# Masked attention on 32x32 parts of TensorE's array, with masks loaded for each tile

### What is the reference?

```python
energy = jnp.einsum('nqhd,nkhd->nhqk', q, k)
energy = jnp.where(mask == 0, jnp.float32(-1e+20), energy)
attn = jax.nn.softmax(energy / math.sqrt(EMBED), axis=3)
out = jnp.einsum('nhql,nlhd->nqhd', attn, v).reshape(N, q_len, HEADS * HEAD_DIM)
return out @ w_out.T + b_out
```

### What was edited?

- Key tiles of block 3 are 128 keys, not 124 (still 13 of them). In `scoreb` of block 3 both the mask and the score matmuls are cut into 32 x 32 parts: the strip of head h (32 rows of the array) times each 32 keys of the tile (32 columns), so 16 mask matmuls and 16 score matmuls in place of 4 and 4. The scores of block 4 and the first-pass maxima of blocks 3 and 4 are cut in the same way; block 2 stays as it was.
- A mask matmul now contracts over 32 rows, so each head's strip needs the mask's 128 key rows folded into 32 partitions. The mask is made once, stored to DRAM (`store_mask`), and loaded again for each of the 208 tiles into one of four places (`load_mask`, four DMAs).
- The step times of the model are altered (`scoreb` of block 3: 2.0 to 1.1, of block 4: 0.88 to 0.95), and both strings of order are new.

```diff
+MASKED_TILES = [(k, min(P, CTX - k)) for k in range(0, CTX, P)]
+MASK_PLACES = 4
...
-        masks = (2.0, (1, 1), 1.5, 0.55) if blk == 3 else (0.88, (4, 4), 0.88, 0.0)
+        masks = (1.1, (16, 16), 1.1, 0.0) if blk == 3 else (0.95, (16, 16), 0.95, 0.0) if blk == 4 else (0.88, (4, 4), 0.88, 0.0)
...
+            if blk == 3:
+                n = (b * GROUPS + g) * NKT + k + MASK_PLACES
+                if n < B * GROUPS * NKT:
+                    emit(on(("load_mask", n), ("tensor", unit)))
...
+                elif kind == "store_mask":
+                    for j in range(GROUP):
+                        sp.dma_start(masks[:, :, j, :].rearrange("k i n -> i k n"), maskT_sb[j * PAD:(j + 1) * PAD, :, :]).then_inc(done_sem, 16)
+                elif kind == "load_mask":
+                    n, = a
+                    for h in range(GROUP):
+                        sp.dma_start(mask_places[n % MASK_PLACES][h * PAD:(h + 1) * PAD, :, :], masks[n % NKT]).then_inc(done_sem, 16)
...
-                    for i in range(2):
+                    for i, j in product(range(2), range(P // PAD)):
                         own = slice(PAD * (2 * hp + i), PAD * (2 * hp + i + 1))
-                        last = pe.matmul(slot[:, i * BANK:i * BANK + CHUNK], queries_low(3, g)[own, q * P:(q + 1) * P],
+                        last = pe.matmul(slot[j * PAD:(j + 1) * PAD, i * BANK:i * BANK + CHUNK],
+                                         queries_low(3, g)[own, q * P + j * PAD:q * P + (j + 1) * PAD],
                                          keys_low(3, g)[own, CTX_CHUNKS[c]:CTX_CHUNKS[c] + CHUNK], start=True, stop=True)
...
+                    across = P if blk == 2 else PAD
+                    parts = [(c0, min(across, kn - c0)) for c0 in range(0, kn, across)]
                     if blk == 3:
-                        past.wait_ge(*at("vector", "mask_keys"))
-                        for h in range(2):
-                            pe.matmul(head_bank(unit, h), ident_b[0:kn, :], maskT_sb[0:kn, k, :],
-                                      start=True, stop=False)
-                    for h in range(GROUP):
-                        own = slice(PAD * h, PAD * h + PAD)
-                        if h == 2:
+                        n = (b * GROUPS + g) * NKT + k
+                        past.wait_ge(*at("dma", "load_mask", n))
+                    for first in (0, 2):
+                        if first:
                             for lane, other in plan.second_free[unit]:
                                 past.wait_ge(*at(lane, *other))
-                        last = pe.matmul(head_bank(unit, h), key_columns(blk, g, k0)[own, :],
-                                         queries_place(blk, g)[own, :], start=blk != 3 or h >= 2, stop=blk != 3 or h < 2)
-                        if h == 1:
-                            last.then_inc(tensor_done, 1)
-                    if blk == 3:
-                        for h in range(2, GROUP):
-                            last = pe.matmul(head_bank(unit, h), ident_b[0:kn, :], maskT_sb[0:kn, k, :],
-                                             start=False, stop=True)
-                    last.then_inc(tensor_done, 1)
+                        if blk == 3:
+                            for h, (c0, cn) in product(range(first, first + 2), parts):
+                                own = slice(PAD * h, PAD * h + cn)
+                                pe.matmul(head_bank(unit, h)[c0:c0 + cn, :], ident_b[own, own],
+                                          mask_places[n % MASK_PLACES][own, c0 // PAD, :], start=True, stop=False)
+                        for h, (c0, cn) in product(range(first, first + 2), parts):
+                            own = slice(PAD * h, PAD * h + PAD)
+                            last = pe.matmul(head_bank(unit, h)[c0:c0 + cn, :], key_columns(blk, g, k0)[own, c0:c0 + cn],
+                                             queries_place(blk, g)[own, :], start=blk != 3, stop=True)
+                        last.then_inc(tensor_done, 1)
```

More of the change, by code:

```diff
@@ L90, in lay_out @@
     ctx = a("ctx_1024")
-    ctx_v = np.ones((B, GROUPS, NKT * CTX_TILE, GROUP, SUMMED), np.float32)
+    ctx_v = np.ones((B, GROUPS, NKT * P, GROUP, SUMMED), np.float32)
     ctx_v[:, :, :CTX, :, :SLIM] = ctx.reshape(B, CTX, GROUPS, GROUP, SLIM).transpose(0, 2, 1, 3, 4)
-    ctx_v = ctx_v.reshape(B, GROUPS, NKT, CTX_TILE, GROUP * SUMMED).transpose(0, 1, 3, 2, 4)
+    ctx_v = ctx_v.reshape(B, GROUPS, NKT, P, GROUP * SUMMED).transpose(0, 1, 3, 2, 4)
     ctx_k = np.zeros((B, GROUPS, P, CTX), np.float32)
@@ L96, in lay_out @@
     ctx_k[:, :, STRIP] = ctx.reshape(B, CTX, GROUPS, GROUP * SLIM).transpose(0, 2, 3, 1)
+    maskT = np.zeros((NKT * P, S), np.int32)
+    maskT[:CTX] = mask.T
+    maskT = maskT.reshape(NKT, P, S).transpose(1, 0, 2)
     kw, wqkv = a("L0_ffn_kw"), a("L1_ffn_W_qkv")
@@ L101, in lay_out @@
         "ctxT": np.ascontiguousarray(ctx.transpose(0, 2, 1)),
-        "maskQ": np.ascontiguousarray(mask), "maskT": np.ascontiguousarray(mask.T),
+        "maskQ": np.ascontiguousarray(mask), "maskT": np.ascontiguousarray(maskT),
         "consts": consts,
@@ L145 @@
[L145 to L149, removed]
@@ L155 @@
-    "33354223657030303113003155113000311130030331156730031333131523435433230303016511033730031561155230037303111003"
-    "73301303115361543233364700013031115675030303113003761162733310037333113003261316437700417100011100701100111000"
-    "111744745575755555555555555656575565576557557656575657565755765657565576575766767677777777"
+    "33333332333333333333333233330030331113003033130311130003111300031333131233433230003111300031130303311330033111"
+    "30003111332343343323003033111300031033111300303311130003111334233333230034112300303311130030331133003311130003"
@@ new lines @@
+    "31112344333003033111300031033111300031333113000311133342343332300303311130003130311130003111300303311133342343"
+    "33230003113003111300031133003311130030331113323233443333000313331130003113300331113000311300311133323434234300"
+    "03130313331130030331113000311130050311133235425335343553000311330033111300031333113003033113005531115523354332"
+    "30005511130035130031333113000313331130030345325165115674333323003313003133311300037555111300031155250331300315"
+    "55311234300453365113000313331130003133311300303311300375631115542335323647000311303033115613003033776511561003"
@@ new lines @@
+    "03311330033776511163442333230030331113000313331130003110337733311303005165116243203055141333530030331303776116"
+    "10030337762611300313337730311133047320011714737334003031333113000311300313331130030331351123254755743533530005"
+    "51113000313331130030331133003311300331115523433323003033111300055111300031330133311300303311153523332434523030"
+    "33130055116423055113000551130031333113003033113651756743354330003113300331130031113000313331130030337136511567"
+    "43333223050031561133003055113003133311300035776511330033111623543333230034776113000315611552303033130037333113"
@@ new lines @@
+    "00311300551765131623345577005336114334000313331130003736113003136113000373611133377342773342373700031113003033"
+    "11300311300313331130003511133232343537755345530003133311300055113031303033155113000313330155511233543352300303"
+    "31113300305511300315611330030765115610337303765113552334534323000311130030331551130030331303111300303311155432"
+    "33343230303076511130030346113030331113003733311300016531155233533230055142305765113003033776511130003756113300"
+    "33113030337165115673433353230034116700031113000313611300303311300373674611133377423732007010111000111700071110"
@@ L158 @@
+    "001114445575755555555555555656575565576557557656575657565575756657565576575766767677777777"
 )
 TURNS_3 = (
[L162 to L165, removed]
@@ L171 @@
[L171 to L174, removed]
+    "00333333333333333333333333333333333333333133331330231333231332323313331332313323333133233213310332120121323332"
@@ new lines @@
+    "31331332313323133332133231332313333213323233331331323313323133231332332313133023133231332313323133233233101323"
+    "13212123120313233320133132331332313323133231332313323133231332332311320333133323133233213313321210324133213241"
+    "21333432337463134231332313323134241343473434241342334132331332314753231423314231463532453364132313245423136346"
+    "33413233133231343433532333271645331324133231323532331336313231324136353241423313321423432333637337431435423313"
+    "43143237371323132413235364132353633132313231324132353231463132346337331335323536313235363332513633364373713233"
@@ new lines @@
+    "61214213233134333734213241423413321424731432433437132431323313323734361323132353233133132413231324132353241364"
+    "13635324132341343433423313323533234136331332313323533231336142631323132353231363331434337734214243132353241364"
+    "53431323313323737343737124365132353641323132353231364132313241423331433354236314231323361423313325756335363313"
```

(51 more changed lines are left out.)

22 lines of the change are left out of this document (1 added, 21 removed).

### What does the profiler show before the change?

The page is one execution under the profiler, slowest core; times in us unless marked ns, Lnnn a source line. Parts: engine busy times, 40 slices in busy tenths (PEclk is TensorE's granted clock), DMA queues, the critical chain, the costliest instruction groups (busy, mean ns, idle before and its releaser), DMA issues.

```text
span 3414.8 us, 45075 instructions
## 1 busy us (share of the span) xinstructions
PE 3261.6 (96%) x18319; PEld 1406.2 (41%) x18335; DVE 1981.4 (58%) x4290; ACT 1437.7 (42%) x1645; POOL 954.6 (28%) x469
## 2 busy tenths in 40 slices
PE   7999999999999999999987979899999999999999
PEld 3444444444434444444433852223333333333344
DVE  4444456554655546655574038776777676766446
ACT  3433344445434454344433213454444444545533
POOL 4655555654465444646300001010000000000000
PEclk9999999999999999999988999999999999999999
DMA  3000000000000000000031511111001111000000
GB/s 151 12 13 13 28 13 13 7 12 32 7 21 12 13 28 12 21 12 7 4 113 51 156 56 23 47 55 36 16 27 33 42 31 33 27 27 16 13 19 19
DMA packets 44601, 108.31 MB, mean 32 GB/s; under 512 B 4833, under 2 KB 23913, under 8 KB 43882
## 3 DMA queue, kind: packets, MB, share of 16 engines
q1 hardware_dynamic: 39018, 90.48, 8.0%
q0 software_dynamic: 5376, 14.95, 1.9%
HBM read 95.20 MB, written 16.78 MB: 33 GB/s over the span
## 4 chain that ended last, share of the span: by engine, by line
PE 85%; DVE 6%; ACT 4%; POOL 3%; issue 1%; DMA 1%; SPq 0%; ACTq 0%; POOLq 0%; DVEq 0%
PE ring L1267 11%; PE pv L1161 10%; PE ring L1150 9%; PE pv L1289 9%; PE ring L1228 3%; PE ring L1260 3%; PE ring L1131 3%; PE ring L1122 3%; PE ring L1108 3%; PE ring L1123 3%; PE ring L1147 3%; PE ring L1109 2%; PE ring L1273 2%; ACT wide L1436 2%; PE ring L1346 2%; PE ring L1327 2%
## 5 line engine op out<-in xcount | busy, mean ns | idle before, releaser
L1533 POOL TENSOR_TENSOR wide<-wide 124x1024 f32<-124x1024 f32 (+1 forms) x341 | 803.5, 2356 | 178.7 <-ACT wide L1429 140.8
L1436 ACT ACTIVATE wide<-ring 124x1024 f32<-124x1024 f32 (+2 forms) x544 | 528.1, 1022 | 532.4 <-PE ring L1267 530.1
L1652 DVE TENSOR_REDUCE max_a<-ring 128x2 f32<-128x802 f32 x512 | 493.7, 991 | 395.7 <-PE ring L1131 395.3
L1429 ACT ACTIVATE wide<-ring 124x1024 f32<-124x1024 f32 (+1 forms) x416 | 425.3, 1027 | 438.1 <-PE ring L1150 384.5
L1680 DVE CUSTOM_DVE_ANT_0 rest<-ring,slim 128x401 bf16<-128x401 f32 x683 | 374.9, 576 | 120.7 <-PE ring L1228 114.9
L1150 PE MATMUL ring<-wide 64*124 64x512 f32 (+1 forms) x1664 | 424.7, 588 | 0.0
L1161 PE MATMUL pv<-wide 124*64 124x512 f32 (+1 forms) x1664 | 411.8, 610 | 8.2 <-ACT wide L1429 8.2
L1690 DVE TENSOR_REDUCE slim<-ring 128x2 f32<-128x1024 f32 x256 | 308.1, 1222 | 112.4 <-PE ring L1240 110.9
L1267 PE MATMUL ring<-slim 32*128 32x512 f32 x2176 | 353.3, 648 | 3.0 <-ACT wide L1436 2.7
L1503 POOL DMA_DIRECT2D slim<-in_ctx_k x16 | 8.9, 560 | 985.6 <-PE ring L1228 937.0
L1530 POOL TENSOR_TENSOR wide<-wide 124x1024 f32<-124x1024 f32 x31 | 73.0, 2356 | 599.3 <-ACT wide L1429 586.0
(11 more groups left out here) (241 smaller groups left out, 4060.1 us busy)
## 6 DMA issues: line engine op xcount, KB each, us to landing
slim<-in_ctx_k SPq DMA_DIRECT2D x16, 800.5 KB, 4.4
wide<-in_w_pair SPq DMA_DIRECT2D x32, 384.0 KB, 3.1
wide<-in_w SPq DMA_DIRECT2D x16, 512.0 KB, 4.9
wide<-in_we SPq DMA_DIRECT2D x16, 512.0 KB, 3.9
slim<-in_ctx_v SPq DMA_DIRECT2D x16, 428.2 KB
wide<-in_ctxT SPq DMA_DIRECT2D x4, 1601.0 KB, 6.6
slim<-in_ctx_k POOLq DMA_DIRECT2D x16, 400.2 KB, 4.7
wide<-padded_x SPq DMA_DIRECT2D x8, 640.0 KB, 4.9
```

What stands on the lines that cost most here:

```text
L1429: sc.activation(exps_a[0:kn, slot_of[unit], :], slot[0:kn, :], ACT.Exp, scale=WIDE ** -0.5).then_inc(scalar_done, 1)
L1436: sc.activation((exps_2 if blk == 2 else exps_34)[0:kn, first + 2 * i:first + 2 * i + 2, :].rearrange("p h n -> p (h n)"), ring_t[0:kn, ba ...
L1533: po.tensor_tensor(sums[0:kn, :], sums[0:kn, :], view, ALU.add).then_inc(pool_done, 1)
L1652: ve.reduce_max(max_a[:, :, q, c], slot.rearrange("p (h n) -> p h n", h=2)[:, :, 0:CHUNK], AX.X).then_inc(vector_done, 1)
```

### How long did it take before?

| | |
|---|---|
| time, median of 3 | 3416.82 us (3416.21 to 3418.89) |
| profiled execution, own time | 3416.62 us |
| its span | 3414.8 us |
| PE busy | 3261.6 us (96%), 18319 matmul instructions |
| DVE busy | 1981.4 us (58%) |
| ACT busy | 1437.7 us (42%) |
| granted TensorE clock, mean | 0.978 |
| DMA | 108.31 MB, mean 32 GB/s |
| the chain that ended last | PE 85%, DVE 6%, ACT 4%, POOL 3% |

### Did it help?

Run time stayed within half a per cent, down by 0.35%.

| | before | after |
|---|---|---|
| time, median of 6 | 3417.84 us | 3406.59 us (3401.69 to 3409.73) |
| ratio | | 0.9965, 95% interval 0.9955 to 0.9975 |
| profiled execution, own time | 3416.62 us | 3409.05 us |
| its span | 3414.8 us | 3407.2 us |

The kernel became 0.35% faster: 11 us, where 146 were forecast, and the time is outside the predicted range.

The account below looks back on a forecast made before the run. TensorE was taken to bound the masked attention stage. The gain was summed as 177 - 26 - 10 + 5 = 146 us, giving 3271 us, with a range of 3210 to 3345.

Parts of the forecast that it names:

- TensorE bounds the stage: Masked attention, slices 25 to 37 of 40: TensorE busy nine tenths or more, VectorE six to eight.
- A masked unit falls from 2.15 to 1.3 us: Masks and scores on 32x32 parts, all working at once: 0.85 us less in each of 208 units, 177 us.
- The first pass of maxima (`max3`), cut into eight matmuls a step, gives back 26 us: Maxima take eight matmuls instead of two; a 0.27 us step grows by 0.05, over 512 steps 26 us lost.
- The mask loads stay off the path: Masks loaded anew, 0.5 MB a unit, land in 4.9 us; four places ahead, a unit each 5.5 us.
- Gain lost to new waits, 10 us: VectorE rises to near eight tenths in masked attention; waits for maxima and exponentials take 10 us off the gain.
- New orders, 5 us gained: The new orders add 5 us of gain.
- The strongest: Four column parts of one row group don't run side by side; unit about 4.6 us, adding 500 us, ending at 3920.
- The milder rival: A unit's 96 instructions are bound by issue, at an assumed 17 ns each 1.6 us a unit; time about 3325 us.

Follow-up runs that it names:

- scores uncut: On top of all masks first, the scores of block 3 by 32x128 parts as before the change (4 matmuls, not 16): 3500.49 us.

### Why was the prediction wrong?

The changed kernel took 3406.59 us in place of 3417.84, where 3271 were forecast. The main cause: the work of TensorE on a masked unit (the masks and scores of four heads and one tile of keys) did not get shorter. The change saved 148 us on the mask matmuls and gave 106 back on the score matmuls, because in the order in which the unit issues them, masks and scores of heads 0 and 1, then masks and scores of heads 2 and 3, the 32x32 parts of the second pair of heads do not start beside those of the first; in half of the units their PSUM bank also came free late. Putting only the masks of heads 2 and 3 behind their scores brought the kernel from 3406.59 to 3352.18 us.

- **TensorE bounds the stage.** This held, though one of the slices read as nine tenths or more, the 26th, shows eight: it was busy 374 to 396 of each 400 us from 2050 to 3250 us before and 377 to 394 after.
- **A masked unit falls from 2.15 to 1.3 us.** This step failed, and it carries nearly the whole miss. It took the scores to stay at 1.07 us when cut into sixteen parts, all at work at once. (Its own terms, 1.07 for the scores and 0.27 for one mask pass, add up to 1.34 and not 1.3, a slip of 8 us.) Measured, a whole unit takes 2.20 us (median); masks and scores together went from 551.2 to 508.8 us of TensorE, 42 us in place of the 177 forecast, and the 135 us between are as much as lies between the forecast gain of 146 us and the measured 11. The masks themselves came near what was said, 221.7 to 73.7 us. The scores rose from 329.5 to 435.1.
- **Why the scores rose.** With all sixteen masks ahead of the sixteen scores, the same matmuls took 1.26 us a unit and the scores 311.2 us; with the wait for the second bank pair moved but the matmuls left in order, the unit stayed at 2.28 us. So what counts is what stands between the scores of the two pairs of heads. The starts in the traces give the bound: a matmul that came late started as soon as the instruction 64 places before it had ended (weight loads counted, and f32 matmuls as two). Where such units were not held up by a bank, the 66th instruction started 0.03 us after the end of the 2nd, the 82nd after the 18th and the 84th after the 20th, and this also explains why the scores of head 3 came late after all those of heads 0 and 1 had started. With all masks first, and with the last masks behind the scores, the 66th is another matmul and shows the same 0.03 us. The ends of matmuls in a trace are modelled, so the number 64 rests on these distances agreeing, not on a run that varied the count alone.
- **The order of the matmuls is about half of it; the late bank is at work in the rest.** A unit writes into two of the three pairs of PSUM banks that the scores pass through, and waits for the second pair in its middle. Of the 135 us that masks and scores took more than forecast, putting the last masks behind the scores removed 71 (508.8 to 437.9). What is left goes with units in which the second pair of heads gets its bank pair late and runs behind the first: with no masks at all the scores took 397.4 us, not 315, and 104 of 240 units were split so (1.76 us, against 1.12 where all sixteen ran at once); in each of the 104 the second pair's first load came 0.04 us after its bank's semaphore. In the changed kernel itself the same 0.04 us stands in 126 of 208 masked units, and in 105 of them the bank came over 0.3 us after the unit's first load; in 80 it was there in time, and the 64 instructions alone hold the second pair back. How many microseconds go to the one and how many to the other was not tried.
- **The first pass of maxima (`max3`), cut into eight matmuls a step, gives back 26 us.** It gave back 25.6 (135.5 to 161.1 us), but the agreement is luck: with the old orders in the changed kernel it took 147.3 us, so only 12 of the 26 come with the cut, and a step alone went from 0.27 to 0.29 us (median), where 0.05 more had been allowed. The other 14 came with the new orders; why was not tried.
- **The mask loads stay off the path.** This held. The DMA share rose from 0.13 to 0.49 from 2050 to 2450 us, a load of 128 KB landed in 2.7 us (four places ahead, a unit each 5.3 us and not 5.5, as thirteen slices over 208 units give), and none of TensorE's twelve listed waits from 2050 to 3200 us is for a mask.
- **Gain lost to new waits, 10 us.** It was 3 us (idle 65.3 to 68.2), since TensorE did not get faster. Where it did get faster, the waits came: 134 us more idle time with all masks first, and that kernel took 3435.92 us in spite of 149 us less work on masks and scores.
- **New orders, 5 us gained.** The sign was wrong, as far as 0.2% can tell. With the old orders the changed kernel took 3399.15 us, against 3406.59. The new ones were found with a unit of 1.1 us, the old ones with 2.0, and 2.2 is what a unit takes.
- **The rivals.** The strongest had it that column parts of one row group do not work side by side, for 3920 us. They do: sixteen scores of block 4 started together and a unit took 1.17 us. The milder rival, a unit bound by the issue of its 96 instructions at 17 ns each, named the right suspect, the number of instructions, but not as a rate: the same 96 took 1.26 us in another order. No row stood behind the 17 ns, and with the forecast's other terms its 1.6 us a unit gives about 3334 us, not 3325.

### What carries over to other kernels?

When a matmul is cut into many small parts that are meant to run at once, count the instructions between the parts that shall overlap, weight loads and both halves of f32 matmuls included; in this case late matmuls started when the instruction 64 places before them had ended. Order them so that long matmuls for different parts follow each other directly; short ones on the same parts belong before the first or behind the last. Don't pay for it with an earlier wait: all masks first made the unit as short as hoped and the kernel slower, because it asked for two bank pairs at once. And measure the duration of a new unit in a trace before an order is searched with it.

### What did the hardware show that was not expected?

- The 66th instruction of a unit, a matmul for another part of the array, started when the instruction 64 places before it had ended, weight loads counted and f32 matmuls as two: 0.03 us after it in the median, in 24 units of the changed kernel, in 33 with the wait moved to the front, in 164 with all masks first and in 16 with the last masks behind the scores. In the 82nd and the 84th, in the first two of these kernels, the earlier instruction is a half f32 score of 0.59 us and not a bf16 mask of 0.38 us, and the distance is the same, so it goes by the end of the earlier instruction and not by its start.
- Matmuls did not all start in the order of the program. In the masked unit at 2323.78 us four matmuls of head 2 started from 2324.19 us on, and the second halves of heads 0 and 1, which come earlier in the program, at 2324.43 to 2324.46: the score that raises the semaphore of the first pair is its 16th in the program and the 20th to start. The same is so in 26 of 79 whole units. The Trainium skill, "TensorE: Matmul & The Clock Gate", section "The mechanism", says that matmuls start and end strictly in order; here the trace differs, and the measurement decides.
- Sixteen f32 matmuls on the sixteen parts do run at once: 16 first halves within 0.11 us from 2427.12, 16 second halves from 0.45 us on, 1.17 us in all, against 1.07 for four matmuls of 32x128.
- New waits went with a lower granted clock, but not in step with their sum. From 2050 to 2450 us TensorE was idle for 26 us at a clock of 0.97 (before), 23 at 0.93 (changed), 27 at 0.91 (old orders), 39 at 0.91 (last masks behind the scores), 45 at 0.77 (wait first), 82 at 0.82 (scores uncut) and 83 at 0.87 (all masks first). What decides it was not tried. It can make a new wait cost more than its own length: with the wait first, idle time from 1880 us on rose by 75 us and TensorE's own time by 65.
